# Layer one's gate product from the split operand in a two-layer graph transformer

### What is the reference?

```python
def _L0_ffn_ref(x, Wg, bg, W1, b1, W2, b2):      # 8 experts, D = 512, H = 64
    logits = xf @ Wg + bg                        # xf: layer norm of the residual, 256 x 512; Wg: 512 x 8
    scores = softmax(logits)
    top_s, top_i = top_k(scores, 1)
    ...
    for e in range(n_experts):
        h = relu(xf @ W1[e] + b1[e]) @ W2[e] + b2[e]
        out = where((idx == e)[:, None], h, out)
    return out * sc[:, None]
```

### What was edited?

The gate weights are cut into high and rest (`wg`, 16 columns a block) during the edge loop. `logits0` takes the rounded tile times both halves and the tile's rest times the high half, into 16 columns, and VectorE adds the two groups of 8. The fp32 copies `fb` go; the first tile is rounded in two halves, and its up products wait for each half by itself. The three filler matmuls (`keep_clock`) go. On TensorE the gate product of the first tile stands behind its up products, that of the second ahead of its own; the turning of the shares and of the gated units stands behind the second tile's up products, and the first tile's expert bias behind its early down products. On VectorE half of the down block's rest is taken ahead of the first residual sum, and the other half ahead of the second tile's rest.

```diff
@@ -126,7 +126,7 @@
 PAIR = (("k1", 1), ("q1", 1))
 ELU = (("q", 1), ("k", 1))
 LN = (("ln0", 2), ("ln1", 2), ("ln2", 2), ("ln3", 2), ("ln5", 2))
-CUTS = (("ln0", 2), ("fold", 4), ("q", 1), ("k", 1), ("v", 2), ("pr_a", 1), ("adj", 2), ("kv", 1), ("pr_b", 1),
+CUTS = (("ln0", 2), ("fold", 4), ("q", 1), ("k", 1), ("v", 2), ("wg", 1), ("pr_a", 1), ("adj", 2), ("kv", 1), ("pr_b", 1),
         ("z", 2), ("ln1", 2), ("h0", 2),
         ("ln2", 2), ("sup", 2), ("k1", 2), ("q1", 2), ("kp", 1), ("v1", 2), ("qp", 1), ("kv1", 2), ("y1", 2),
         ("ln4", 2))
@@ -134,7 +134,7 @@
     "b2_hi": B2, "b2_lo": B2, "shares_hi": SHARES, "shares_lo": SHARES, "fs": SECOND,
     "sq": SECOND, "sum": SECOND, "norm": PAIR, "nb": PAIR, "min": ELU, "exp": ELU,
     "bn": LN, "mv": LN, "var": LN, "rstd": LN, "xn": NORMS,
-    "turned": NORMS, "hi": tuple(c for c in CUTS if c[0] != "ln4"), "lo": CUTS,
+    "turned": NORMS, "hi": tuple((c[0], 3) if c[0] == "ln1" else c for c in CUTS if c[0] != "ln4"), "lo": CUTS,
     "f": (("q", 1), ("k", 1), ("kv", 2), ("k1", 2), ("q1", 2), ("v1", 2)),
     "done": (("fold", 4), ("q", 1), ("k", 1), ("v", 2), ("g_a", 1), ("kv", 1), ("g_b", 1), ("z", 2),
              ("agg0", 2), ("o", 2),
@@ -221,6 +221,8 @@
         rows = sb("rows", [P, 3, D])
         colsb = sb("colsb", [P, COLS])
         smr = sb("small_raw", [P, SMALL])
+        wg = sb("wg", [P, KT, 2 * E0], F32R)
+        wg_raw = smr[:, SM_WG:SM_WG + KT * E0].rearrange("p (k e) -> p k e", k=KT)
         b2s = sb("b2s", [96, D])
         wf2s = sb("wf2s", [P, D])
         wf1s = sb("wf1s", [P, KT, 64])
@@ -693,54 +695,57 @@
             pe.wait_ge(sem("mixed0"), NT)
 
             def logits0(tt):
-                pe.wait_ge(sem("ln1_full"), tt + 1)
+                pe.wait_ge(sem("wg_lo"), nth("wg_lo", 1))
+                pe.wait_ge(sem("ln1_lo"), nth("ln1_lo", tt + 1))
+                o = bank[(4, 1)[tt]]
                 for kt in range(KT):
                     a = slice(kt * T + tt * P, kt * T + (tt + 1) * P)
-                    b = slice(SM_WG + kt * E0, SM_WG + (kt + 1) * E0)
-                    ins = pe.matmul(bank[(4, 1)[tt]][:, 8:16], fb[:, a], smr[:, b], start=(kt == 0),
-                                    stop=(kt == KT - 1))
+                    pe.matmul(o[:, 8:8 + 2 * E0], xT_hi[:, a], wg[:, kt, :], start=(kt == 0), stop=False)
+                for kt in range(KT):
+                    a = slice(kt * T + tt * P, kt * T + (tt + 1) * P)
+                    ins = pe.matmul(o[:, 8:8 + E0], xT_lo[:, a], wg[:, kt, 0:E0], start=False, stop=(kt == KT - 1))
                 ins.then_inc(sem("lg0_done"), 1)
 
             pe.wait_ge(sem("x1"), 1)
             row_sum(bank[2], 1)
             turn("ln1", 0)
-            keep_clock(3, 0, adj_hi[:, 0, :])
-            logits0(0)
             weights_ready(pe, UP0)
             units = [token_parts(xT_hi, xT_lo, UP0, tt) for tt in range(NT)]
-            pe.wait_ge(sem("ln1_hi"), nth("ln1_hi", 1))
-            early(bank[2][:, :], units[0], "a", False)
+            for h in range(2):
+                pe.wait_ge(sem("ln1_hi"), nth("ln1_hi", h + 1))
+                early(bank[2][:, :], units[0][2 * h:2 * h + 2], "a", False)
             turn("ln1", 1)
             after_low(bank[2][:, :], units[0], "a", "ln1_lo", 1).then_inc(sem("ffn0_up"), 1)
+            logits0(0)
+            pe.wait_ge(sem("x1"), 2)
+            row_sum(bank[3], 1)
+            logits0(1)
+            pe.wait_ge(sem("ln1_hi"), nth("ln1_hi", 3))
+            early(bank[3][:, :], units[1], "a", False)
+            after_low(bank[3][:, :], units[1], "a", "ln1_lo", 2).then_inc(sem("ffn0_up"), 1)
             def turn_shares(tt):
                 pe.wait_ge(sem("comb0"), tt + 1)
                 pe.transpose(bank[(5, 4)[tt]][0:96, 0:P], comb[:, tt, 0:96], ident[:, :])\
                   .then_inc(sem("comb0_turned"), 1)
 
-            pe.wait_ge(sem("x1"), 2)
-            row_sum(bank[3], 1)
-            logits0(1)
-            pe.wait_ge(sem("ln1_hi"), nth("ln1_hi", 2))
-            early(bank[3][:, :], units[1], "a", False)
             turn_shares(0)
             turn("h0", 0)
-            after_low(bank[3][:, :], units[1], "a", "ln1_lo", 2).then_inc(sem("ffn0_up"), 1)
             turn_shares(1)
 
             def expert_bias(tt):
                 a = slice(tt * P, (tt + 1) * P)
                 pe.wait_ge(sem("b2_0_lo"), 1)
                 pe.wait_ge(sem("shares0_lo"), tt + 1)
-                pe.matmul(bank[tt][:, :], cT_hi[0:96, a], b2_hi[0:96, :], start=True, stop=False)
+                pe.matmul(bank[tt][:, :], cT_hi[0:96, a], b2_hi[0:96, :], start=(tt == 1), stop=False)
 
             weights_ready(pe, DOWN0)
             units = [[(wide_hi[:, m * T + tt * P:m * T + (tt + 1) * P], wide_lo[:, m * T + tt * P:m * T + (tt + 1) * P],
                        w_hi[DOWN0 % SLOTS][:, m * D:(m + 1) * D], w_lo[DOWN0 % SLOTS][:, m * D:(m + 1) * D])
                       for m in range(KT)] for tt in range(NT)]
+            pe.wait_ge(sem("h0_hi"), nth("h0_hi", 1))
+            early(bank[0][:, :], units[0], "a")
+            turn("h0", 1)
             expert_bias(0)
-            pe.wait_ge(sem("h0_hi"), nth("h0_hi", 1))
-            early(bank[0][:, :], units[0], "a", False)
-            turn("h0", 1)
             after_low(bank[0][:, :], units[0], "a", "h0_lo", 1).then_inc(sem("ffn0_out"), 1)
             expert_bias(1)
             pe.wait_ge(sem("h0_hi"), nth("h0_hi", 2))
@@ -1037,6 +1042,7 @@
                 if j == 30:
                     high("rows", wide_hi[0:STACK, 1024:1024 + D], rows[0:STACK, ROW_V1, :], "rows0_in", 16)
                 if j == 31:
+                    high("wg", wg[:, :, 0:E0], wg_raw, "small_in", 16)
                     high("pr_a", pr_hi[:, 0:D], bank[6][:, :], "g_a_done", 1)
             for h in range(2):
                 high("adj", adj_hi[:, h, :], bank[h][:, :], "hot_used", ET)
@@ -1048,10 +1054,12 @@
             high_block(4)
             high_block(5)
             for tt in range(NT):
-                act.wait_ge(sem("ln1_turned"), nth("ln1_turned", tt + 1))
-                act.activation(tile_of(fb, tt), tile_of_bank(6 + tt), ACT.Copy).then_inc(sem("ln1_full"), 1)
-                high_turned("ln1", xT_hi, tt)
-                if tt == 0:
+                if tt == 1:
+                    high_turned("ln1", xT_hi, tt)
+                else:
+                    for h in range(2):
+                        high("ln1", tile_of(xT_hi, 0)[:, 2 * h:2 * h + 2, :], tile_of_bank(6)[:, 2 * h:2 * h + 2, :],
+                             "ln1_turned", 1)
                     act.wait_ge(sem("o_done"), nth("o_done", 2))
                     high("b2_0", b2_hi[0:96, :], b2s[0:96, :], "b2_0_in", 16)
                     high_block(6)
@@ -1344,6 +1352,7 @@
                     tt = (j - 26) // 4
                     low("v", values(v_lo, tt), halves(bank[4 + tt]), values(v_hi, tt), tt + 1)
                 if j == 32:
+                    low("wg", wg[:, :, E0:2 * E0], wg_raw, wg[:, :, 0:E0])
                     low("pr_a", pr_lo[:, 0:D], bank[6][:, :], pr_hi[:, 0:D])
             low_half(OUT0, 0)
             dve.wait_ge(sem("kv_done"), nth("kv_done", 1))
@@ -1389,9 +1398,9 @@
                 dve.scalar_tensor_tensor(out=base[:, tt, :], in0=bank[tt][:, :], scalar=degr[:, tt:tt + 1],
                                          in1=xs[:, tt, :], op0=ALU.mult, op1=ALU.add).then_inc(sem("mixed0"), 1)
             low_block(3)
+            low_half(4, 0)
             def low_ln1(tt):
-                dve.wait_ge(sem("ln1_full"), tt + 1)
-                low("ln1", tile_of(xT_lo, tt), tile_of(fb, tt), tile_of(xT_hi, tt), tt + 1)
+                low("ln1", tile_of(xT_lo, tt), tile_of_bank(6 + tt), tile_of(xT_hi, tt), tt + 2)
 
             for tt in range(NT):
                 dve.wait_ge(sem("o_done"), nth("o_done", tt + 1))
@@ -1429,7 +1438,10 @@
                 dve.wait_ge(sem("lg0_done"), nth("lg0_done", tt + 1))
                 dve.tensor_tensor(lg[:, tt, 0:E0], bank[(4, 1)[tt]][:, 8:16], bgs[:, :],
                                   ALU.add).then_inc(sem("lg0"), 1)
-                dve.wait_ge(sem("lg0"), tt + 1)
+                dve.wait_ge(sem("lg0"), 2 * tt + 1)
+                dve.tensor_tensor(lg[:, tt, 0:E0], bank[(4, 1)[tt]][:, 8 + E0:8 + 2 * E0], lg[:, tt, 0:E0],
+                                  ALU.add).then_inc(sem("lg0"), 1)
+                dve.wait_ge(sem("lg0"), 2 * tt + 2)
                 select(0, tt, 1)
 
             def gate_weight(tt):
@@ -1451,13 +1463,13 @@
                                          in1=comb[:, tt, 0:E0].unsqueeze(2).to_broadcast([P, E0, DFF]),
                                          op0=ALU.max, op1=ALU.mult).then_inc(sem("h0_xn"), 1)
 
+            low("b2_0", b2_hi[32:64, :], b2s[32:64, :], b2_hi[32:64, :])
+            low_half(4, 1)
+            low_ln1(1)
             gate_pick(0)
-            low("b2_0", b2_hi[32:64, :], b2s[32:64, :], b2_hi[32:64, :])
```

(4 more changed lines are left out.)

### What does the profiler show before the change?

One profiled execution on the slowest core, in us unless ns is written; L12 is line 12 of the kernel. 1 busy time (PEld: TensorE's weight loads), 2 busy tenths in 40 slices (PEclk: granted clock), 3 DMA queues, 4 the chain that ended last, 5 costly groups with the idle time before them and its releaser, 6 DMA issues.

```text
span 264.0 us, 4305 instructions
## 1 busy us (share of the span) xinstructions
PE 257.9 (98%) x1571; PEld 224.8 (85%) x1571; DVE 208.5 (79%) x401; ACT 136.8 (52%) x210; POOL 17.4 (7%) x29
## 2 busy tenths in 40 slices
PE   7999999999999899999989999999999999999995
PEld 7999888887777689997878989889898998989874
DVE  6959899899899699868788999996766768683244
ACT  6577745867344256586145975454455544452022
POOL 3100000000100128000040000000000000000010
DMA  5996422004424349414401736884454740000002
GB/s 137 388 375 262 181 60 99 0 2 159 159 73 149 139 159 341 139 42 159 159 0 24 295 99 215 328 318 159 159 186 164 268 141 35 0 0 0 2 0 79
DMA packets 7756, 37.32 MB, mean 141 GB/s; under 512 B 1593, under 2 KB 1849, under 8 KB 3774
## 3 DMA queue, kind: packets, MB, share of 16 engines
q1 hardware_dynamic: 7598, 37.10, 39.4%
q10 hardware_dynamic: 144, 0.03, 0.1%
HBM read 36.60 MB, written 0.52 MB: 141 GB/s over the span
## 4 chain that ended last, share of the span: by engine, by line
PE 87%; DVE 10%; ACT 1%; issue 1%; POOL 0%; DVEq 0%; POOLq 0%; ACTq 0%
PE bank L425 21%; PE bank L427 20%; PE bank L426 20%; PE bank L493 5%; PE bank L443 4%; PE bank L432 3%; PE bank L434 3%; PE bank L492 3%; DVE w_lo L1225 2%; PE bank L468 2%; DVE wide_lo L1217 1%; PE bank L546 1%; PE bank L505 1%; PE bank L928 1%; PE bank L940 1%
## 5 line engine op out<-in xcount | busy, mean ns | idle before, releaser
L1225 DVE TENSOR_TENSOR w_lo<-raw,w_hi 128x2048 fp32r<-128x2048 f32 x29 | 66.0, 2286 | 12.4 <-ACT w_hi L973 12.3
L973 ACT ACTIVATE w_hi<-raw 128x2048 fp32r<-128x2048 f32 x30 | 57.2, 1914 | 18.9 <-PE bank L427 18.9
L425 PE MATMUL bank<-xT_hi,w_hi 128*128 128x256 f32 x176 | 50.5, 287 | 0.0
L427 PE MATMUL bank<-xT_hi,w_lo 128*128 128x256 f32 x176 | 49.7, 282 | 0.0
L426 PE MATMUL bank<-xT_lo,w_hi 128*128 128x256 f32 x176 | 49.7, 282 | 0.0
L425 PEld LDWEIGHTS bank<-xT_hi,w_hi 128*128 128x128 f32 x176 | 33.6, 191 | 0.8 <-DVE w_lo L1225 0.3
L426 PEld LDWEIGHTS bank<-xT_lo,w_hi 128*128 128x128 f32 x176 | 33.6, 191 | 0.4
L427 PEld LDWEIGHTS bank<-xT_hi,w_lo 128*128 128x128 f32 x176 | 33.6, 191 | 0.0
L425 PE MATMUL bank<-w_hi,wide_hi 128*128 128x512 f32 x80 | 31.9, 398 | 0.0
L1074 ACT ACTIVATE fa<-bank,colsb 128x256 f32<-128x256 f32 x40 | 16.6, 475 | 29.2 <-PE bank L427 29.2
L427 PE MATMUL bank<-w_hi,wide_lo 128*128 128x512 f32 x80 | 31.6, 395 | 0.0
(11 more groups left out here) (338 smaller groups left out, 547.2 us busy)
## 6 DMA issues: line engine op xcount, KB each, us to landing
raw<-stream SPq DMA_DIRECT2D x31, 1024.0 KB, 4.8
raw<-stream SPq DMA_DIRECT2D x8, 256.0 KB, 5.7
xs<-x SPq DMA_DIRECT2D x2, 256.0 KB, 5.1
rows<-rows SPq DMA_DIRECT2D x1, 512.0 KB, 8.2
rows<-rows SPq DMA_DIRECT2D x1, 256.0 KB, 5.2
out<-xs SPq DMA_DIRECT2D x1, 256.0 KB, 2.0
out<-xs SPq DMA_DIRECT2D x2, 128.0 KB, 1.9
b2s<-b SPq DMA_DIRECT2D x1, 192.0 KB, 8.0
```

The costliest lines, as they stand in the source:

```text
L425: pe.matmul(o, a_hi, b_hi, start=first, stop=False)
L427: return pe.matmul(o, a_lo, b_hi, start=False, stop=last)
L973: act.activation(w_hi[i % SLOTS][:, :], raw[:, r % RAWS, :], ACT.Copy).then_inc(sem("hi_cut"), 1)
L1225: dve.tensor_tensor(w_lo[i % SLOTS][:, :], raw[:, raw_index(i) % RAWS, :], f32(w_hi[i % SLOTS][:, :]), ALU.subtract).then_inc(sem("raw_use ...
```

### How long did it take before?

| | before |
|---|---|
| device time, median of 3 | 265.36 us |
| profiled execution: its own time, its span | 265.89 us, 264.0 us |
| granted TensorE clock, mean | 1.00 |
| busy share: TensorE, VectorE, ScalarE, GpSimd | 98%, 79%, 52%, 7% |
| chain that ended last: TensorE, VectorE, ScalarE, issue | 87%, 10%, 1%, 1% |
| stage 69 to 74 us: TensorE, VectorE, ScalarE busy | 5.00, 4.56, 3.40 of 5.00 us |
| stage 74 to 80 us | 6.00, 5.50, 2.48 of 6.00 us |
| stage 80 to 88 us | 7.49, 7.06, 2.67 of 8.00 us |

### What happened to the run time?

Run time went up by 1.6%.

| | before | after |
|---|---|---|
| device time, median of 4 | 265.35 us | 269.63 us (269.27 to 269.75) |
| profiled execution: its own time, its span | 265.89 us, 264.0 us | 269.27 us, 267.5 us |
| granted TensorE clock, mean | 1.00 | 0.994 |
| wait for the last stores | 1.4 us | 2.5 us |

The ratio of after to before is 1.0157, with a 95% interval from 1.0138 to 1.0176: 4.28 us slower. The forecast was 266.8 us.

A forecast was written before the change was run, and what follows sets the result against it. VectorE was taken to decide when almost never idle TensorE gets operands, with later stages bound by TensorE. The terms 0.1 + 0.9 + 0.6 - 0.2 = 1.4 us, plus about 0.1, gave 266.8 us, range 265.3 to 268.4.

The forecast's parts named there:

- The up products start as before: Stage start: 1.1 us of start comes back, the VectorE delay eats it; up products begin at about 71.8; +0.1 us.
- the first residual sum comes 1.02 us later, where 1.2 were forecast: VectorE: half a down block ahead of the first residual sum makes it, its norm and transposes about 1.2 us later.
- The gate product between the products costs 0.9 us: TensorE: the gate product now stands between products and costs about 0.9 us.
- the first tile's gated units leave 1.5 us later: VectorE: expert pick starts near 76.2 instead of 72.5, so tile one's gated units leave about 1.5 us later.
- TensorE waits 0.6 us for their rounding: TensorE: rounding of tile one's gated units, no longer hidden behind tile two's low products, costs about 0.6 us of waiting.
- the next weight block's rest: VectorE's queue: this rest, at 81.57 before, starts about 1.5 us later, with the low part TensorE awaits at 86.37.
- The bias behind the early products returns 0.2 us.: TensorE: the bias moved behind the early products returns 0.2 us.
- Upwards, the idle that the filler covered could lower the granted clock.: Upward risk on TensorE: idle once covered by the filler could lower the clock; no size or chance of its own.
- Two more small additions and a cut of the gate weights add about 0.1.: Small extra work: two more additions and the cutting of the gate weights, about 0.1 us together.
- The way to the other side: VectorE's queue has more slack, TensorE alone sets the end, filler's 0.94 us comes off: 264.4 us; chance of faster 0.14.

### Why was the prediction wrong?

The forecast was 266.8 us, from 265.3 to 268.4, and the change came to 269.63. The direction was right, and so was the size of what the new order of the gate product costs; two costs that the sum did not hold make up most of the difference.

The changed kernel is slower for three reasons of like size. About 1.5 us are a fall of TensorE's clock from 2.4 to 1.2 GHz between 77.1 and 80.5 us, right behind the two gate products: the twelve passes of the second tile's up product took 4.42 us there, against 2.95 us before. About 1.6 us are the new order of gate product and gating: measured from the end of the output projection, which the change does not touch, the rest of the next weight block comes 3.11 us later than before, and 1.64 us are left without the clock's 1.47. About 1.1 us are a longer wait behind the last stores (2.5 instead of 1.4 us), for which the changed stage is not needed. They sum to 4.2 of the 4.28 us. Without the clock's part the time would be about 268.2 us, inside the range; without the longer wait alone it would be about 268.5 us, just outside.

- *The up products start as before, because the delay of VectorE eats the gain (forecast +0.1 us).* Measured from the end of the output projection, they start at 3.77 us before and at 3.74 us after, and the first residual sum comes 1.02 us later, where 1.2 were forecast. Right. With the moved half of the weight block's rest put back, the up products started 0.98 us earlier, but the down products only 0.2 us. VectorE has to do the 1.2 us somewhere before the second tile's rest, and the second gate product then waits for it.
- *The gate product between the products costs 0.9 us, the first tile's gated units leave 1.5 us later, and TensorE waits 0.6 us for their rounding.* The second tile's up products start 0.76 us later, the units leave 1.55 us later, and the wait is 0.67 us. The sizes are right, the link between the last two is not: the units were ready at 79.10 us and were turned only at 81.16, because their turning now stands behind the second tile's up products on TensorE. It is that place, and not the late leaving, that puts the rounding in the open. For the next weight block's rest 1.5 us were forecast, and 1.64 us are left without the clock. In the run that had fillers back and the gate products apart, and kept the clock, it was 1.53 us; that run has another order on VectorE, so a match this close is partly luck.
- *The bias behind the early products returns 0.2 us.* The trace does not show this gain. The bias product still takes 0.32 us of TensorE's time (84.84 to 85.16) ahead of the low products, and no run tried it alone.
- *"Upwards, the idle that the filler covered could lower the granted clock."* This is the step that failed. The fall was left out of the sum, without a price, and given a trigger that does not account for it alone; it cost 1.47 us. The changed kernel takes the fillers out and also lets its two gate products (16 and 8 columns) start 1.3 us apart, where 4.7 us lay between their starts before; after that the clock was low in all four executions. With fillers over the idle of the stage's start, it still fell in three of four. With those fillers and the gate products 3.3 us apart, it fell in none of four, and the time was 267.80 us. In the kernel before, with the fillers alone taken out, it fell in four of ten, and those took 267.25 us against 265.27 in the median. So both the fillers and the distance between the gate products matter. The Trainium skill, "TensorE: Matmul & The Clock Gate", part 1 on the clock gate, says that the gate follows how busy the engine has lately been, and that the same kernel varies between runs. The four in ten agree with the second; for the first, the recorded busy time is no guide here, as TensorE was recorded as busy for all of 72 to 78 us and the clock fell at 77.1. Whether the distance alone would hold the clock, without fillers, was not tried.
- *"Two more small additions and a cut of the gate weights add about 0.1."* The price left out the end of the kernel. The changed VectorE stream has 534 instructions in the trace (those that only wait included) where 532 stood, and two memsets of one unused column each, added to the start of the kernel before, made it 266.71 instead of 265.59 us and stretched the wait behind the last stores from 1.4 to 2.5 us. The Trainium skill, "Runtime: NRT & Kernel Launch", section on instruction fetch mechanics, says that the engines fetch their code in blocks over DMA queues while they run and that the cost of a block's border is mostly hidden. It was hidden in the kernel before, whose last 8 KB packet of code came after the end; in the changed kernel the packet stood ahead of the last store's receipt, which came 0.3 us behind the others, and the measurement decides. The other 0.65 us of the longer wait lie behind that receipt and are not explained by any packet. The trace does not name the engine of the packet; that it is VectorE's is inferred from which stream's length moves it.

The way to the other side, by which the fillers' 0.94 us would come off, did not open: with the fillers alone taken out of the kernel before, and the clock kept, the up products still started 3.77 us after the output projection.

What was missed is not the size of a term but two prices: the fall of the clock was left outside the sum, and the tail was not looked at.

### What carries over to other kernels?

When a change takes filler matmuls away or regroups small products, price the fall of the clock from rows at either level and put it into the sum with a chance of its own: it cost 1.5 to 2.0 us here, about as much as the new order of the work. When a block is moved inside an engine's full queue, look for the next consumer that waits for what it now delays; here the move was worth 0.2 us. When a time differs by about a microsecond with nothing to show in the stages, compare the waits for the last stores, and test with a pair of idle instructions before blaming the change.

### What did the runs show of the hardware?

- Two memsets of one column each, at the start of VectorE's stream, made a 265.6 us kernel 1.12 us slower (interval of the ratio 1.0031 to 1.007). The wait behind the last stores grew from 1.4 to 2.5 us; a packet of code stands there ahead of the last receipt, but covers only 0.3 to 0.4 us of it.
- Without its three fillers (0.94 us of matmuls) the kernel before kept a mean clock of 1.00 in six executions and had 0.994 in four; the same program, 2.0 us apart.
- Six fillers at the start of the stage did not protect a stretch that began about 7 us behind them: in the profiled execution TensorE was busy for 2.90 of 3 us from 69 to 72 us, and the clock was at 0.60 from 78 to 81.
- The clock fell though TensorE was recorded as busy for 6.00 of 6 us from 72 to 78 us, the fall coming at 77.1 us.
